# Cross-attention on 16 heads: scores from Q and K head by head, block transposes on VectorE, U in fp32

**Profiler page.** One profiled execution on the slowest core, in us unless ns is written; L12 is line 12 of the kernel. 1 busy time (PEld: TensorE's weight loads), 2 busy tenths in 40 slices (PEclk: granted clock), 3 DMA queues, 4 the chain that ended last, 5 costly groups with the idle time before them and its releaser, 6 DMA issues.

```text
span 689.1 us, 12791 instructions
## 1 busy us (share of the span) xinstructions
PE 663.5 (96%) x4156; PEld 467.7 (68%) x4156; DVE 463.6 (67%) x720; ACT 520.8 (76%) x926; POOL 375.5 (54%) x291
## 2 busy tenths in 40 slices
PE   7998999999999999999999999999999999999887
PEld 7865667667766766776676677667667666766666
DVE  2538777676766767676676767767676776767860
ACT  3578887887778788777878877887887788777660
POOL 0416656555664665566466556646655664665551
PEclk9999999999999999999999999999999999999997
DMA  5103231322313132231313323231332323122331
GB/s 145 54 1 85 53 85 45 79 70 69 89 50 84 42 78 70 69 87 50 84 40 75 75 69 84 53 84 38 75 77 69 83 54 84 36 57 62 73 81 47
DMA packets 97702, 46.59 MB, mean 68 GB/s; under 512 B 21840, under 2 KB 97360, under 8 KB 97680
## 3 DMA queue, kind: packets, MB, share of 16 engines
q1 hardware_dynamic: 97104, 45.76, 27.2%
q10 hardware_dynamic: 576, 0.53, 0.3%
HBM read 16.52 MB, written 4.19 MB: 30 GB/s over the span
## 4 chain that ended last, share of the span: by engine, by line
PE 86%; ACT 5%; DVE 4%; issue 2%; DMA 2%; SPq 0%; POOLq 0%; POOL 0%; ACTq 0%; DVEq 0%
PE ps_s L799 17%; PE ps_r L875 14%; PE ps_r L693 10%; PE ps_r L851 8%; PE ps_r L694 8%; PE ps_r L695 8%; PE ps_o L693 5%; PE ps_o L695 5%; PE ps_o L694 5%; ACT h_t L452 2%; DVE ct_lo L587 2%; DVE p_lo L636 1%; DMA c_in<-in_ctx 1%; ACT ct_hi L443 1%; PE ps_r L700 1%
## 5 line engine op out<-in xcount | busy, mean ns | idle before, releaser
L413 POOL TENSOR_TENSOR p_sb<-p_sb,rowinv 128x1024 f32<-128x1024 f32 x64 | 121.7, 1902 | 230.0 <-DVE rowinv L658 230.0
L426 POOL TENSOR_TENSOR u_sb<-u_all,u_sb 96x512 fp32r<-96x512 f32 x128 | 162.0, 1286 | 25.9 <-ACT u_all L482 25.7
L459 ACT ACTIVATE g_sb<-ps_r 128x512 f32<-128x512 f32 x240 | 142.7, 600 | 40.0 <-PE ps_r L695 33.7
L474 ACT ACTIVATE u_sb<-ps_r 96x512 fp32r<-96x512 f32 x256 | 132.7, 593 | 20.4 <-PE ps_r L875 20.3
L799 PE MATMUL ps_s<-g_sb,h_t 128*64 128x512 f32 x512 | 124.0, 605 | 0.4 <-ACT h_t L452 0.4
L467 ACT ACTIVATE p_hi<-ps_r 128x512 fp32r<-128x512 f32 x128 | 69.6, 595 | 72.5 <-PE ps_r L851 72.5
L693 PE MATMUL ps_o<-u_sb,b_hi 128*128 128x256 f32 (+1 forms) x396 | 122.1, 308 | 0.8 <-DMA u_sb<-u_sb 0.8
L636 DVE TENSOR_TENSOR p_lo<-ps_r,p_hi 128x512 fp32r<-128x512 f32 x128 | 82.2, 685 | 58.5 <-ACT p_hi L467 58.5
L695 PE MATMUL ps_o<-u_sb,b_lo 128*128 128x256 f32 (+1 forms) x396 | 112.8, 285 | 0.0
L694 PE MATMUL ps_o<-u_sb,b_hi 128*128 128x256 f32 (+1 forms) x396 | 112.6, 284 | 0.0
L643 DVE TENSOR_TENSOR u_sb<-ps_r,u_sb 96x512 fp32r<-96x512 f32 x128 | 82.0, 680 | 42.6 <-ACT u_sb L474 42.4
(11 more groups left out here) (84 smaller groups left out, 912.3 us busy)
## 6 DMA issues: line engine op xcount, KB each, us to landing
u_sb<-u_sb SPq DMA_DIRECT2D x192, 128.0 KB, 2.4
c_in<-in_ctx SPq DMA_DIRECT2D x32, 192.0 KB, 3.4
x_in<-in_x SPq DMA_DIRECT2D x16, 256.0 KB, 3.0
x_res<-in_x SPq DMA_DIRECT2D x32, 128.0 KB, 2.5
out_x<-x_res SPq DMA_DIRECT2D x32, 128.0 KB, 2.4
g_sb<-in_L_xattn_Wq ACTq DMA_DIRECT2D x1, 512.0 KB, 5.5
g_sb<-in_L_xattn_Wo SPq DMA_DIRECT2D x1, 512.0 KB, 10.1
g_sb<-in_L_xattn_Wk SPq DMA_DIRECT2D x1, 384.0 KB, 5.0
```

What stands on the lines that cost most here:

```text
L413: nc.gpsimd.tensor_tensor(probs[:, :, :], probs[:, :, :], rowinv[:, :].unsqueeze(2).to_broadcast([P128, HEADS, NK]), ALU.mult).then_inc(p_ ...
L426: nc.gpsimd.tensor_tensor(u_chunk(u_lo, p, c), u_all[n][:, :].rearrange("p (h q) -> p h q", q=NQ), u_chunk(u_hi, p, c).bitcast(F32), ALU.s ...
L459: nc.scalar.activation(g_sb[(p // GP + 1) % 2][:, HSTEP * (p % GP) + i, :], g_bank(i, step_like(it, p)), ACT.Copy).then_inc(g_out, 1)
L474: nc.scalar.activation(u_chunk(u_hi, p, c), u_bank(c), ACT.Copy).then_inc(u_hi_done, 1)
```

**Timings so far.**

- device time, median of 3 runs (range): 687.76 us (685.01 to 696.38)
- the profiled execution: its time, its span: 691.06 us, 689.1 us
- busy share PE / PE weight load / DVE / ACT / POOL: 96% / 68% / 67% / 76% / 54%
- granted PE clock, mean: 0.993 of full speed
- chain that ended last, PE's share: 86% of the span
- start of U of three pairs in turn: 300.47, 311.02, 320.66 us
- DVE, 128x1024 subtraction of the maximum (L672), row sum (L654), mean: 1220 ns, 1220 ns
- ACT, Exp of 128x1024 (L523), eviction to o_t (L527), mean: 1059 ns, 474 ns
- DVE, low part of U, 96x512 (L643) / reciprocal (L658) / x_res (L629), mean: 680 ns / 254 ns / 424 ns
- DMA queues, share of 16 engines: 27.2%

**Computes.**

```python
# x (128, 64, 128), ctx (128, 64, 96); 16 heads of 64; all float32
h = layernorm(x) * gamma + beta
Q, K, V = h @ Wq, ctx @ Wk, ctx @ Wv        # each split into 16 heads of 64
attn = softmax(Q K^T per head) * 64 ** -0.5 # 64 queries x 64 keys
out = x + concat_heads(attn @ V) @ Wo + bo
```

**Patch.** Groups are of two pairs. For each group Q = Wq^T h^T and K = Wk^T ctx^T are made (fp32r, three products each, 256 tokens), two head pairs to a bank, four banks ("units") to a step, and ACT takes every bank out. The scores of a pair are 32 fp32 products of 64 rows, 64 columns of weights and 64 moving columns, each in a quarter of the array. P is not transposed on PE: DVE transposes its 32x32 blocks in SBUF. U is 8 fp32 products of 512 columns, on 32 rows each, with the context laid out by blocks of 32 keys (loaded by 8 DMAs a group); P and the context have no high and low parts any more. The U chunks are of 32 queries and all heads. The folded A is gone, B and the last product stay. Units 2 and 3 use the banks of the scores, so they wait for the subtraction of the maximum, and the next scores wait until ACT has taken them out. Cut to its core:

```diff
-GP = 4
+GP = 2
@@ tensor
-            def scores(it, p):
-                ...
-                if r == 0:
-                    wait(pe, xt_out, it, p, lambda P: P // GP + 1)
-                    wait(pe, g_out, it, p, g_count)
-                for half in range(2):
-                    for s in range(2):
-                        tok = (2 * r + s) * NK
-                        last = nc.tensor.matmul(ps_s[64 * s:64 * s + 64, half, :], h_t[g][:, tok:tok + NK],
-                                                g_sb[g][:, HP * half:HP * half + HP, tok:tok + NK],
-                                                start=True, stop=True)
+            def scores(it, p):
+                g = p // GP % 2
+                wait(pe, sub_done, it, p, lambda P: P)
+                wait(pe, proj_out, it, p, proj_count)
+                ...
+                for c in range(HP):
+                    for par in range(2):
+                        rows = slice(64 * par, 64 * par + 64)
+                        for s in range(2):
+                            tok = slice(p % GP * P128 + s * NQ, p % GP * P128 + s * NQ + NQ)
+                            last = nc.tensor.matmul(ps_s[64 * s:64 * s + 64, par, c * NK:(c + 1) * NK],
+                                                    q_sb[g][rows, c, tok], k_sb[g][rows, c, tok],
+                                                    start=True, stop=True)
+                last.then_inc(s_done, 1)
-            def softmax_half(it, p, half):       # eight transposes of P on PE
-                ...
-            def g_head(it, p, i):                # G, four heads a step, 512 columns
-                ...
+            def project(dst, kind, c, buf):
+                for i in range(2):
+                    if kind == 0:
+                        last = split_product(dst[:, i, :], wq_hi[:, c + i, :], wq_lo[:, c + i, :],
+                                             h_hi[buf][:, :], h_lo[buf][:, :])
+                    else:
+                        last = split_product(dst[:, i, :], wk_hi[:, c + i, :], wk_lo[:, c + i, :],
+                                             ct_hi[buf][:, :], ct_lo[buf][:, :])
+                return last
+            def proj(it, p, unit):
+                ...
+                elif unit == 1:
+                    wait(pe, u_all_done, it, p, lambda P: pair_count(P + 1, POOL_CHUNKS))
+                elif unit == 2:
+                    wait(pe, ct_lo_done, it, p, lambda P: P // GP + 2)
+                    wait(pe, sub_done, it, p, lambda P: P + 1)
+                project(proj_bank(unit), unit // 2, 4 * r + 2 * (unit % 2), buf).then_inc(proj_done, 1)
+            # proj_bank(unit): (ps_x, ps_u[:, 3, :], ps_s[:, 0, :], ps_s[:, 1, :])[unit]
-                for keys_part, probs, first, final in ((c_hh, p_hi, True, False), (c_hh, p_lo, False, False),
-                                                       (c_ll, p_hi, False, True)):
-                    for par in range(2):
-                        rows = slice(64 * par, 64 * par + 64)
-                        last = nc.tensor.matmul(ps_r[0:DC, U_BANK[2 * s + par], :], keys_part[g][rows, seq, :],
-                                                probs[rows, :, 64 * s:64 * s + 64], start=first, stop=final)
+            def u_product(it, p):
+                like, g, t = step_like(it, p), (p - 1) // GP % 2, (p - 1) % GP
+                wait(pe, p_t_done, it, p, lambda P: P)
+                ...
+                for b in range(2):
+                    for c in range(CHUNKS):
+                        rows = slice(BLK * c, BLK * (c + 1))
+                        last = nc.tensor.matmul(ps_u[0:DC, c, :], c_blk[g][rows, t, b, :], p_t[(p - 1) % 2][rows, b, :, :],
+                                                start=(b == 0), stop=(b == 1))
+            def step(it, p):
+                ...
+                    scores(it, p)
+                ...                              # rows, keys, queries
+                    quad(it, p, 0)
+                    quad(it, p, 1)
+                ...
+                    for unit in range(UNITS):
+                        proj(it, p, unit)
+                ...
+                    u_product(it, p)
@@ vector, one step
+                    wait(dve, p_done, it, p, lambda P: P)
+                    wait(dve, u_done, it, p, lambda P: CHUNKS * (P - 2))
+                    nc.vector.transpose(p_t[(p - 1) % 2][:, :, :, :].rearrange("p b h q -> p h b q"),
+                                        p_sb[(p - 1) % 2][:, :, :].rearrange("p h (b k) -> p h b k", k=BLK)
+                                        ).then_inc(p_t_done, 1)
+                ...                              # row maximum; keys_low / queries_high; x_res;
+                ...                              # subtraction; u_low x2; row sum; reciprocal
@@ scalar, one step
+                ...                              # u_high x3; keys_high / queries_all; u_high; u_whole x2
+                    nc.scalar.activation(flat, flat, ACT.Exp).then_inc(exp_done, 1)
+                ...                              # o_t in every second step
+                if has_proj(like):
+                    for unit in range(UNITS):
+                        proj(it, p, unit)
@@ gpsimd, one step
+                ...                              # queries_low or norm_root; u_lo x2; norm_scale
+                    wait(pool, inv_done, it, p, lambda P: P + 1)
+                    probs = p_sb[p % 2]
+                    nc.gpsimd.tensor_tensor(probs[:, :, :], probs[:, :, :],
+                                            rowinv[:, :].unsqueeze(2).to_broadcast([P128, HEADS, NK]),
+                                            ALU.mult).then_inc(p_done, 1)
```

More of the change, by code:

```diff
@@ L41 @@
 PAIRS = SEQS // 2
-GP = 4
-GSEQ = 2 * GP
-GTOK = GSEQ * NK
+GP = 2
 GROUPS = PAIRS // GP
-DTOK = 2 * P128
+GTOK = GP * P128
 BODY = 2 * GP
 ITERS = PAIRS // BODY
+TAIL = 5
 WARM = 8
[L52 to L62, removed]
+UNITS = 4
 QUADS = HEADS // 4
@@ L66, with has_s, has_proj, has_keys @@
 DVE_CHUNKS = 2
[L71 to L93, removed]
+POOL_CHUNKS = CHUNKS - DVE_CHUNKS
+BLK = 32
+def has_s(P):
+    return P < PAIRS
+def has_proj(P):
+    return P // GP + 1 < GROUPS
+def has_keys(P):
+    return P % GP == 0 and P // GP + 2 < GROUPS
+def has_queries(P):
+    return P % GP == 1 and P // GP + 2 < GROUPS
+def has_stats(P):
+    return P % GP == 1 and P // GP + 3 < GROUPS
 def has_u(P):
+    return 1 <= P <= PAIRS
+def has_evict(P):
     return 2 <= P <= PAIRS + 1
 def has_last(P):
-    return 5 <= P <= PAIRS + 4
+    return 4 <= P <= PAIRS + 3
 def has_rows(P):
     return 6 <= P <= PAIRS + 4 and P % 2 == 0
-def g_count(P):
-    return HSTEP * min(P, PAIRS - GP)
-def u_count(P, n):
+def proj_count(P):
+    return UNITS * min(P, PAIRS - GP)
+def pair_count(P, n):
     return n * min(max(P - 2, 0), PAIRS)
@@ L123, in rows_count @@
     return max(0, (P - 5) // 2)
[L126 to L133, removed]
 def xattn_kernel(nc, x, ctx_768, Wq, Wk, Wv, Wo, bo, gamma, beta, out):
     x_dram = x.rearrange("(g t two) s d -> g (two s) t d", t=GP, two=2)
-    c_dram = ctx_768.rearrange("(g b) k d -> g k b d", b=GSEQ)
-    xd_dram = x.rearrange("(n t two) s d -> n (two s) t d", t=2, two=2)
+    c_dram = ctx_768.rearrange("(g t two) s d -> g (two s) t d", t=GP, two=2)
+    blk_dram = ctx_768.rearrange("(g t two) (b k) d -> g t two k b d", t=GP, two=2, k=BLK)
     o_dram = out.rearrange("(n t two) s d -> n (two s) t d", t=2, two=2)
@@ L163, in xattn_kernel @@
[L163 to L166, removed]
+        b_fourth = [sb(f"b_fourth{i}", [DC, QUADS, DQ], F32R) for i in range(2)]
+        c_t = [sb(f"c_t{i}", [P128, GP, DC]) for i in range(2)]
+        c_blk = [sb(f"c_blk{i}", [P128, GP, 2, DC]) for i in range(2)]
+        ct_hi = [sb(f"ct_hi{i}", [DC, GTOK], F32R) for i in range(2)]
+        ct_lo = [sb(f"ct_lo{i}", [DC, GTOK], F32R) for i in range(2)]
@@ L167, in xattn_kernel @@
+        h_all = [sb(f"h_all{i}", [DQ, GTOK]) for i in range(2)]
+        h_hi = [sb(f"h_hi{i}", [DQ, GTOK], F32R) for i in range(2)]
+        h_lo = [sb(f"h_lo{i}", [DQ, GTOK], F32R) for i in range(2)]
+        x_in = [sb(f"x_in{i}", [P128, GP, DQ]) for i in range(2)]
         xn = sb("xn", [P128, GP, DQ])
         p_sb = [sb(f"p_sb{i}", [P128, HEADS, NK]) for i in range(2)]
-        p_hi = sb("p_hi", [P128, HP, P128], F32R)
-        p_lo = sb("p_lo", [P128, HP, P128], F32R)
+        p_t = [sb(f"p_t{i}", [P128, 2, HEADS, BLK]) for i in range(2)]
@@ L171, in xattn_kernel @@
         x_res = [sb(f"x_res{i}", [P128, 2, DQ]) for i in range(2)]
-        o_t = sb("o_t", [DQ, DTOK])
+        o_t = sb("o_t", [DQ, GTOK])
         rowmax = sb("rowmax", [P128, HEADS])
@@ L245, in step_like, with run @@
         def step_like(it, p):
-            return BODY * it + p if isinstance(it, int) else BODY + p
+            return BODY * it + p if isinstance(it, int) else 2 * BODY + p
         def number(eng, it, per_body, p):
```

(234 more changed lines are left out.)

630 lines of the change are left out of this document (208 added, 422 removed).

**Estimate beforehand.** TensorE was taken to bound the kernel before; after the change, two loops of 9.8 and 9.9 us, plus some for shared engines, gave 10.0 us per pair. With 64 pairs and 25 us for start and tail: 665 us, range 630 to 725.

**Outcome.** The edit cost 10.5% of the run time.

The changed kernel takes 760.17 us (759.25 to 761.62), the kernel before 690.06 us in the same runs: a ratio of 1.1045, 95% interval 1.0968 to 1.1122. The ratio is of fast runs alone, so it leaves out the slowest run of the kernel before (696.38 us). The forecast was 665 us.

What follows compares the result with a forecast made beforehand.

Steps and rivals of the forecast that it cites:

- TensorE's own work per pair: On TensorE: projections about unchanged, transposes minus 0.87 us, U plus 0.3, scores plus 0.8; stays near 10 us.
- the scores: On TensorE: 32 products of 64 columns, two passes each; 4.7 us one behind the other, 1 perfectly side by side, taken as 2.7.
- U, put at 1.87 us: On TensorE: fp32 U with four tiles side by side costs two turns of a 512-column product, plus 0.3 us.
- The first of the two loops of the forecast: Scores, row maximum, keys or queries and residual, subtraction, Exp, o_t, four evictions, then next scores, with handovers: 9.8 us.
- The loop through VectorE and GpSimd: GpSimd's scaling, block transpose, maximum, subtraction, two low parts, row sum, reciprocal, normalisation, small ones and handovers: 9.9 us.
- Start and tail: Time of the kernel outside the 64 pairs, put at 25 us.
- The strongest way to slower: On TensorE: quarter products not side by side, scores 4.7 us, kernel near 780 us; partly so, near 720.
- the even chance of a faster kernel: Whole kernel: chance 0.50 of being faster by over 2%, against 0.19 within 2% and 0.31 slower by over 2%.

**Why the prediction was wrong.**

**TensorE's work: one term too high.** The forecast was that TensorE's own work per pair would stay near 10 us, with the scores somewhere between 1 and 4.7 us and taken as 2.7. They take 1.16 us, and U, put at 1.87 us, takes 1.90. At full clock TensorE is busy for 8.74 us in a step, with the new waits or without them, so it alone left room for a kernel well under the old 690 us. The scores' 64 instructions one behind the other would be 4.7 us, by the 0.074 us of a 64-column transpose in the kernel before (an estimate); 1.16 us is a quarter of that. The Trainium skill, "TensorEngine Tiling (Array Packing)", Tiling Modes, says that different tiles can load weights and multiply in parallel; the trace agrees, with 1.16 us for 32 products of 64x64x64 in two passes each, each in a quarter of the array. The first of the two loops of the forecast, through the scores and ScalarE's evictions, was put at 9.8 us; with the measured scores the same sum is 8.3, and TensorE waited for those evictions for 3.4 us in the whole kernel, so this loop did not set the period.

**The loop through VectorE and GpSimd: this is the step that failed.** The forecast summed this second loop over one average step and came to 9.9 us. Each instruction cost about what was assumed (the scaling of P 1.90 us, the block transpose 1.245), and in a step without a new norm the loop takes 9.2 us, from one reciprocal on VectorE to the next (426.59 to 435.81 us). In the step with one it takes 12.2 us (414.42 to 426.59). The sum left out what stands in GpSimd's queue between the reciprocal and the scaling. In every second step GpSimd took the root of the norm first and waited for the variance until 413.3 us; its two low parts of U, whose input was ready at 411.1, ran behind that, the scaling of x (which makes xn, the normalised input) behind them, and the scaling of P began 3.56 us after the reciprocal was done. Through the block transpose, the row maximum and the high part of h, all on VectorE in this order, the delay reached TensorE's projections: a wait of 2.31 us, beside one of 1.10 us for xn. Two steps take 21.26 us at full clock instead of the 20.0 that were forecast, which is 40 us over 32 periods.

**The clock: not in the forecast at all.** After most of these waits TensorE was granted its lower level, 1.2 GHz, for some 7 us; the mean over the kernel is 0.908 of full speed, 0.993 before. The forecast put this at nothing. With 2.2 us of repeated products put where TensorE had waited 2.3 us, the mean clock rose to 0.978 and the kernel took 727 us, 33 us less, with more work. The Trainium skill, "TensorE: Matmul & The Clock Gate", What's actually happening, has the gate follow how busy the array has been; by that rule filling the wait helps, and the trace agrees, with 0.978 against 0.908.

**Start and tail.** They were put at 25 us and are 39 us in the kernel with the wait filled (a span of 726 us less 32 periods of 21.46) and 45 us in the one with GpSimd's new order (627 us less 32 of 18.20). The longer period (40 us), start and tail (14 us by the first of these) and the clock (33 us) make 87 of the 95 us between 665 and 760. Filling the wait also lengthened the period by 0.2 us; counted 32 times, this puts the clock at 39 us and the sum at 93.

**The main cause.** It is the order of GpSimd's queue, not the new products. With the same instructions on every engine, and only that order changed in every second step (both low parts of U, then the root, the scaling of P and the scaling of x), the kernel took 629.96 us against 760.17, and 0.9154 (0.9085 to 0.9223) of the kernel before. Of the 130 us about 33 are the clock, by the run with the wait filled, in which two steps took 21.46 us. The other 97 are the longer steps: with the new order two steps took 18.20 us, and 32 x (21.46 - 18.20) = 104 us, less the 6 us by which start and tail are longer there, is 98. With P scaled before x and the rest of the order kept, the kernel took 723.4 us, since the wait for xn grew to 3.0 us; with only one of the two low parts let past the root it took 695.2 us.

**The strongest way to slower named a wrong mechanism.** It was that the quarter products would not run side by side. They do, and the kernel was slower all the same. The range, 630 to 725 us, and the even chance of a faster kernel were built on averages of a step, while the delay sits in every second step alone.

**What to carry to other kernels.**

When one engine's queue holds work of several chains, write its instructions down in order for each kind of step, with the time at which each one's input is ready: an early instruction with a late input costs its wait to all behind it, even on an engine that is 50% busy. When a change makes TensorE's own work cheaper, look for the wait that then shows, and for the clock after it; a few microseconds of waiting were here paid twice. A kernel that is slower after a change may hold a good change with a bad order: here they were 130 us apart.

**What the runs showed of the hardware that was not expected.**

- 64 instructions of 64x64 weights and 64 fp32 columns, in four quarters of the array, take 1.16 us, 18 ns each; in the kernel before, eight 64-column transposes took 0.59 us, 74 ns each.
- Waits of 1.10 and 2.31 us, with 2.2 us of products between them, were enough for the clock to be halved in most periods of the changed kernel. With P scaled before x, a single wait of 3.0 us in a period did it too, again in most periods (mean clock 0.913). With one low part let past the root, so did one of 2.3 us beside short ones under 0.4 us, though less (0.951). With the whole new order, one wait of 1.08 us in 18.2 us didn't: the clock was 1.00 over 100 us.
- Adding about 69 us of matmuls (32 x 18 x 0.12) where TensorE waited made a kernel 33 us faster (760.17 to 727.29).
